# Another order of projections, transposes and outputs in a local attention kernel

## The diff under test

Only the list of the local attention block is changed. Its 32 entries stay the same and stand in another order at other steps. Notable moves: Tk1 from step 0 to 4, v3 from 15 to 12, Ti0 from 12 to 13, Th0' and Th1' from 24 and 25 to 22, o1 from 27 to 31, k1' from 37 to 36, v1' from 38 to 40, and o2 from 35 to 41, just ahead of o3.

```diff
@@ -621,11 +621,11 @@
 
 
 
-    ORDER = [(0, "Tq1"), (0, "Tk1"), (1, "q2"), (3, "v2"), (5, "k2"), (7, "q3"), (9, "Tq2"), (9, "k3"),
-             (11, "Tk2"), (12, "Ti0"), (15, "v3"), (18, "Tq3"), (18, "Tk3"), (19, "o0"), (20, "Ti1"),
-             (24, "Th0'"), (25, "Th1'"), (25, "Th2'"), (26, "Th3'"), (26, "q0'"), (27, "o1"), (28, "k0'"),
-             (28, "Ti2"), (31, "q1'"), (33, "Tq0'"), (33, "v0'"), (34, "Tk0'"), (35, "o2"), (36, "Ti3"),
-             (37, "k1'"), (38, "v1'"), (41, "o3")]
+    ORDER = [(0, "Tq1"), (1, "q2"), (3, "v2"), (4, "Tk1"), (5, "k2"), (7, "q3"), (9, "k3"), (9, "Tq2"),
+             (11, "Tk2"), (12, "v3"), (13, "Ti0"), (18, "Tq3"), (19, "o0"), (20, "Tk3"), (21, "Ti1"),
+             (22, "Th0'"), (22, "Th1'"), (25, "Th2'"), (26, "Th3'"), (26, "q0'"), (27, "k0'"), (30, "Ti2"),
+             (31, "o1"), (31, "q1'"), (33, "Tq0'"), (33, "Tk0'"), (34, "v0'"), (35, "Ti3"), (36, "k1'"),
+             (40, "v1'"), (41, "o2"), (41, "o3")]
     AHEAD_OF_LOOP = ["Th0", "Th1", "Th2", "Th3", "q0", "k0", "q1", "k1", "v0", "v1", "Tq0", "Tk0"]
     LAST_STEP = ORDER[-1][0]
     G = len(ORDER)
```

## The computation

```python
def _layer(x, wqkv, qs, ksc, wo, lg, lb, w1, b1, w2, b2):
    h = shift_token(x)                       # upper half of the features from the token before
    q, k, v = split(h @ wqkv, 3)             # 8 heads of 64
    q = l2norm(q) * qs
    k = l2norm(k) * ksc
    q, k = rotary_xpos(q, k)
    o = local_attention(q, k, v)             # window 256, each query sees the 256 keys before it and itself
    x = x + o @ wo
    ...                                      # then the MLP
for l in range(2):
    x = _layer(x, ...)
```

## The kernel as it stood

| | |
|---|---|
| time, median of 3 | 3759.42 us (3753.97 to 3759.57) |
| profiled execution | 3756.38 us, span 3754.6 us |
| TensorE matmul busy | 3437.1 us, 92% of the span |
| VectorE, ScalarE, GpSimd busy | 45%, 34%, 24% |
| granted clock, mean | 0.963 |

### One profiled run, no edit

One profiled execution on the slowest core, in us unless ns is written; L12 is line 12 of the kernel. 1 busy time (PEld: TensorE's weight loads), 2 busy tenths in 40 slices (PEclk: granted clock), 3 DMA queues, 4 the chain that ended last, 5 costly groups with the idle time before them and its releaser, 6 DMA issues. The chain is left out here.

```text
span 3754.6 us, 54174 instructions
## 1 busy us (share of the span) xinstructions
PE 3437.1 (92%) x18464; PEld 2596.1 (69%) x18464; DVE 1694.3 (45%) x3634; ACT 1271.9 (34%) x3140; POOL 895.3 (24%) x785
## 2 busy tenths in 40 slices
PE   7898896999999959999999979999999599999998
PEld 5666665666666647777777756666666477777776
DVE  4555554555555544333333245555555443333332
ACT  4445453444445421111111144444454111111111
POOL 2111115444444433000000044444444330000000
PEclk9999997999999979999999989999999799999999
DMA  2111102000000031000000020000000321111110
GB/s 78 62 46 43 64 32 89 23 24 23 24 24 24 12 107 59 25 27 22 25 28 25 15 78 24 24 24 21 24 26 12 104 59 29 27 23 22 27 28 12
DMA packets 105994, 137.42 MB, mean 37 GB/s; under 512 B 21994, under 2 KB 50650, under 8 KB 105708
## 3 DMA queue, kind: packets, MB, share of 16 engines
q1 hardware_dynamic: 101100, 125.29, 10.2%
q0 software_dynamic: 4608, 8.39, 1.5%
HBM read 83.33 MB, written 50.33 MB: 36 GB/s over the span
## 5 line engine op out<-in xcount | busy, mean ns | idle before, releaser
L19 PE MATMUL up_mlp<-hT_hi_mlp,w_hi_mlp 128*128 128x512 f32 (+1 forms) x1408 | 562.0, 399 | 15.1 <-DVE hT_lo_mlp L1401 11.3
L20 PE MATMUL up_mlp<-hT_lo_mlp,w_hi_mlp 128*128 128x512 f32 (+1 forms) x1408 | 559.5, 397 | 0.0
L21 PE MATMUL up_mlp<-hT_hi_mlp,w_lo_mlp 128*128 128x512 f32 (+1 forms) x1408 | 558.9, 397 | 0.0
L1409 DVE SCALAR_TENSOR_TENSOR u_mlp<-up_mlp,b_col_mlp,gelu_mlp 128x512 f32<-128x512 f32 (+1 forms) x176 | 132.2, 751 | 881.0 <-ACT gelu_mlp L1352 881.0
L1352 ACT ACTIVATE gelu_mlp<-up_mlp,b_col_mlp 128x512 f32<-128x512 f32 (+1 forms) x176 | 120.9, 687 | 1024.0 <-PE up_mlp L21 1023.9
L1033 DVE CUSTOM_DVE_ANT_0 score_att<-s_bank_att,mask_att,rnorm_att 128x384 f32<-128x384 f32 (+2 forms) x512 | 247.6, 514 | 300.5 <-PE s_bank_att L875 269.7
L963 ACT ACTIVATE prob_att<-score_att,low_att 128x384 f32<-128x384 f32 (+2 forms) x512 | 273.6, 535 | 318.6 <-DVE low_att L1033 267.9
L19 PE MATMUL gen_att<-w_hi_att,hT_hi_att 128*128 128x512 f32 x768 | 326.9, 426 | 28.5 <-ACT qT_att L946 17.7
L791 POOL TENSOR_TENSOR rot_cos_att<-raw_att,tab_att 128x512 f32<-128x512 f32 x128 | 170.4, 1331 | 715.8 <-ACT raw_att L941 715.8
L19 PEld LDWEIGHTS up_mlp<-hT_hi_mlp,w_hi_mlp 128*128 128x128 f32 (+1 forms) x1408 | 261.5, 186 | 91.7 <-DVE hT_lo_mlp L1401 15.0
L20 PE MATMUL gen_att<-w_lo_att,hT_hi_att 128*128 128x512 f32 x768 | 311.0, 405 | 0.0
(11 more groups left out here) (154 smaller groups left out, 6032.8 us busy)
## 6 DMA issues: line engine op xcount, KB each, us to landing
z_att<-z SPq DMA_DIRECT2D x16, 1024.0 KB, 5.6
y<-z_att SPq DMA_DIRECT2D x64, 256.0 KB, 2.0
y_mlp<-y SPq DMA_DIRECT2D x16, 1024.0 KB
w_raw_mlp<-in_L_ffn_w_dram SPq DMA_DIRECT2D x60, 256.0 KB, 3.7
x_cross<-in_x_dram SPq DMA_DIRECT2D x8, 1024.0 KB, 6.1
out_dram<-x_cross SPq DMA_DIRECT2D x32, 256.0 KB, 2.1
z<-z_cross SPq DMA_DIRECT2D x32, 256.0 KB, 2.1
z<-y_mlp SPq DMA_DIRECT2D x32, 256.0 KB, 2.2
```

The lines of the kernel that those rows point to most:

```text
L19: pe.matmul(out, lhs_hi, rhs_hi, start=first, stop=False)
L20: pe.matmul(out, lhs_hi, rhs_lo, start=False, stop=False)
L21: return pe.matmul(out, lhs_lo, rhs_hi, start=False, stop=last)
L1409: dve.scalar_tensor_tensor(out=u[0:r, :], in0=bank[pair_of(p, place(c, last))][0:r, :], scalar=b1_col[0:r, 0, c:c + 1], in1=gelu[0:r, :], ...
```

## On the chip

Change in run time: -4.1%.

The changed kernel takes 3604.89 us (median of 4 runs, 3599.47 to 3607.21), the kernel before 3756.69 us beside it. The ratio is 0.9594, with a 95% interval of 0.9577 to 0.961: 152 us less, over two and a half times the 59 us that were forecast. The number of matmuls is the same, 18464. The span is 3605.0 us against 3754.6 us; the stretch that TensorE has no matmul in work (span less busy time) falls from 317.5 to 214.5 us, and the busy time itself from 3437.1 to 3390.5 us. So 103 us are idle time and 47 us are matmuls that take less time.

The account below looks back on a forecast made before the run. The prediction took TensorE, running its list in order, as the limit. 3759 less 40 (o3's wait), 15 (q2's wait) and 15 (clock dips), plus 12 (scores' wait), gave 3701, stated as 3700 us, range 3674 to 3734 us.

Parts of the forecast that it names:

- That TensorE limits these blocks, and that only its idle time counts: Attention blocks: TensorE runs its list in order, losing time only where it stands idle or crawls after standing idle.
- That the wait of the last output projection for the split (40.1 us) goes whole: Each sequence's end: v1' and o2 run while the split is made, so all 40 us of o3's wait go.
- That q2 runs under the loop turn's wait, 15 us of 23.7: Loop turn: with Tk1 at step 4, q2 runs under the wait for ScalarE's read of Tq1; 15 us gained.
- That only those two waits give time back: Attention blocks: two waits matter, o3's for the split (40 us) and q2's for ScalarE's read of Tq1 (15 us).
- That scores would wait 12 us more for VectorE's low, as steps 13 to 18 have no projection: Steps 13 to 18 and 28 to 30: no projection between score pairs, so 12 us is added to the 22.3 us wait.
- That nine dips of the clock, 15 us, are spared: After TensorE's waits: one low-clock dip at the loop turn loses 1.7 us; nine such dips spared, 15 us.

## Looking back

### Why the forecast had the right side and well under half the size

The forecast was 3700 us with a range of 3674 to 3734 us; the kernel took 3604.9, outside it. The chances (0.92 for faster) were on the right side. Two steps failed: the scores were to wait 12 us more and waited 20 us less, and two rows of waits that gave back 26 us were put at nothing. The gain from the clock was put at half its size.

**Main cause.** The new order puts other work, in most places a projection of 12 matmuls, in front of the points where TensorE used to stand idle for another engine. Five such waits in the two attention blocks fell from 113.4 to 3.3 us in all, TensorE's idle time fell by 103 us, and with the idle times the stretches of low clock behind them went, so that the same 18464 matmuls took 47 us less busy time. Three edits out of the list (Tk1, the transposes of the turned k of tile 1, from step 0 to 4; v3 from 15 to 12 with Ti0 to 13; v1' to 40 and o2 to 41) gave 118 us of the 152 by themselves; with the other moves three more waits fell by 28.8 us, the idle time by 22.7 us net, and the time by the last 30.

**That TensorE limits these blocks, and that only its idle time counts:** right. Removing a wait gave time back in each run whose wait did not turn up again elsewhere.

**That the wait of the last output projection for the split (40.1 us) goes whole:** right for this row, and 0.5 us were left even with the end of the list changed alone. But that kernel was only 32 us faster. Moving o2 away uncovered the weighted values (14.7 us of wait against 1.7). With only v1' moved, half of the wait stayed and the transposes Tk1 waited 17 us more for GpSimd; it was 5.7 us faster. The full gain needs other moves beside it: Tk1 late, and something long in o2's old place (the changed list has v0' at 34, and the weighted values wait 1.2 us there).

**That q2 runs under the loop turn's wait, 15 us of 23.7:** right in mechanism and nearly in size, but the row was not all q2's. Of its 28 waits 16, of 0.4 us each and 6.0 us in all, are the output projection o0 waiting for ScalarE's read of Tk3. With Tk1 alone moved the 17.7 us of q2 went, and in the changed kernel none of the row is left, as o0 no longer stands right behind Tk3 either. At a loop turn q2 starts 2.4 us before ScalarE reads Tq1, and v2 does not wait.

**That only those two waits give time back:** this step failed. Tk1 at step 0 stood 7.8 us at the start of each of the two blocks for GpSimd (2.9 us for one power of -0.5, then the scaling), 16.7 us in all. Tk1 at step 4 has q2 and v2 ahead of it. Its row was in the view of waits from which the forecast took its three. The 10.6 us that the input transposes Th2' waited for VectorE's read of Th0' were left out as well, and fell to 1.3.

**That scores would wait 12 us more for VectorE's low, as steps 13 to 18 have no projection:** wrong in sign. The wait fell by 20.3 us. All 16 waits were at a single place, step 14 of each sequence, where VectorE was behind with the sums and sines of k3; v3 moved from 15 to 12 lies in front of that place. With v3 and Ti0 moved alone, the kernel was 28 us faster. In the changed kernel two waits of 1.0 us are left, both at the start of a block and none is at steps 13 to 18 or 28 to 30. I had counted the steps without a projection and not read what the 16 waits of 1.4 us had in common.

**That nine dips of the clock, 15 us, are spared:** the mechanism right, the size half. In the blocks before, 19 stretches of low clock lost 33.0 us of work, and one of 1.7 us is left in the changed kernel. The granted clock in them was down to 0.50, that is 1.2 of 2.4 GHz, and matmuls of 512 columns started 0.43 us apart against 0.23. The Trainium skill, page "TensorE: Matmul & The Clock Gate", section "Wait — 56ns, not 53.3ns?", gives 426.7 and 215.7 ns from start to start for matmuls of that size at the two levels. The trace agrees at the low level; its 0.23 us at the high one is a little more.

**The rest of the busy time:** TensorE's busy time fell by 47 us, and the stretches of low clock account for 31. The other 16 us lie almost wholly in matmuls that stand next to an idle time. Two neighbours in the kernel before:

```profile
640.66 0.39 PE L20 MATMUL gen_att<-w_lo_att,hT_hi_att 128*128 128x512 f32 x1
...
640.89 0.40 PE L21 MATMUL gen_att<-w_hi_att,hT_lo_att 128*128 128x512 f32 x1
```

Each is shown for about 0.4 us, but the next one starts 0.23 us later, so that only the last one before an idle time counts in full. Between the first and the last scores of the two blocks 82 such places became 10, which is about 12 us. The first matmuls after a wait are shown longer too (1.10 us for a group of four against 0.70), another 4 us. As their ends are modelled, these 16 us are a part of the same pauses, which are longer than the idle time that is shown for them.

**The sum as it came out,** in us of the profiled runs: 40 for the split's wait, 24 for the row of q2 and o0, 20 for the scores, 26 for the two rows left out, less 7 of small waits that came in, is the 103 of idle time; 31 for the clock and 16 for the matmuls beside the waits is the 47 of busy time.

**What stays open:** none of the other moves was run alone, so how their 30 us divide is not known, nor why the three edits together give 21 us more than their single gains.

### What to carry to other kernels

When one engine limits and runs a fixed list in order, take every row of its waits, small and rare ones too, and ask of each which long group, free of that dependency, can stand directly in front of it. A move pays only if the time saved is not waited for again one group further on, so moves belong together: here three edits gave 32, 37 and 28 us alone, 97 in all, and 118 us as one. A row of waits can hold two causes, so look at where its waits stand before pricing it. A gap in the list is no danger by itself; the backlog of the engine that is waited for at that step decides.

### What the runs showed of the hardware

TensorE's clock fell to half after idle times as short as 1.3 us, in stretches of about 4 us, and not after each: of the 16 waits of scores for low, 1.3 to 1.5 us each, 4 had one behind them in the kernel before and 13 in the kernel with v1' moved alone. In the changed kernel, with 0.9 and 0.8 us idle at a loop turn, none had; the one stretch left follows an idle time of 1.98 us at such a turn, in which TensorE waited for nothing that the profile shows. A wait removed is therefore worth more than its own length: in the run with v3 moved alone 17.9 us of idle time and 14.1 us of busy time went. Some 7 us of the busy time are the clock (25.7 us of lost work against 33.0); the rest lies with the matmuls next to the idle times.

At the four loop turns of the attention blocks before the change, VectorE stood for 2.7 to 3.0 us in which it waited for nothing that the profile shows. The changed order still has that pause (2.7 to 3.0 us at three of its four turns), while TensorE has a pause of this kind of 0.7 to 2.0 us at each; q2 now runs under VectorE's.

VectorE's two halves of the sine product for k3 took 1.07 and 1.48 us where GpSimd was at work beside them, and 0.42 us each some five microseconds earlier, for q3, where it was in its power of -0.5. Over the kernel before, the second half took 1.48 to 1.52 us in the 32 cases beside GpSimd's product with the table (L791) and 0.41 to 0.42 us in the other 96. At 0.42 us each the low at step 14 would come 1.7 us sooner, an estimate from these rows, and the scores waited 1.3 to 1.5 us for it. No run tested this.
